# Attention probabilities of two key tiles stored side by side, with a new dealing of the maximum chunks

## The edit

Where a buffer holds two pieces (two key tiles that need different query columns), the second piece is now stored directly to the left of the first, in the score bank and in the buffer, instead of in its own query columns; the row of columns that they fill is put through one exponential a head instead of one a piece. The last two buffers of units 1 and 2 of every pair (indices 0 and 1 in `PLAN`), with 256 and 128 columns, become one buffer of 384, so that a phase is always one buffer. Matmuls, mask selects, and additions by GpSimd remain one for each piece. `phase_time` no longer counts the columns of a WEIGHED phase twice.

```diff
-def phase_time(pieces, role):
+def phase_time(pieces):
...
-    return scores + 0.0017 * columns * (2 if role == WEIGHED else 1) + 0.35
+    return scores + 0.0017 * columns + 0.35
...
 PLAN = [
-    [[((0,), TAKEN)], [((1,), TAKEN)], [((2,), POOLED), ((3,), POOLED)]],
-    [[((4,), TAKEN)], [((0,), TAKEN)], [((1,), POOLED)], [((2,), WEIGHED)], [((5,), POOLED)], [((3,), WEIGHED)],
-     [((6,), POOLED), ((7,), POOLED)]],
...
+    [((0,), TAKEN), ((1,), TAKEN), ((2, 3), POOLED)],
+    [((4,), TAKEN), ((0,), TAKEN), ((1,), POOLED), ((2,), WEIGHED), ((5,), POOLED), ((3,), WEIGHED),
+     ((6, 7), POOLED)],
...
+            at = pieces[-1][4] - (end - start) if pieces else start
+            assert at >= 0 and (pieces or end == TG)
+            pieces.append((key, start, mid, end, at))
...
             def exponents(gs, h):
...
                 if gs >= 4 and h == 0:
 
-                    act.wait_ge(weighed, slots[gs - 4][1] + 1)
-                    if slots[gs - 4][3] != WEIGHED:
+                    act.wait_ge(weighed, gs - 3)
+                    if slots[gs - 4][2] != WEIGHED:
                         act.wait_ge(added, added_by[gs - 4])
                 tile = gs * QPG + h
                 act.wait_ge(scores_done, tile + 1)
-                for key, start, mid, end in pieces:
-                    last = act.activation(probs[gs % 4][:, h, start:end], ps_s[tile % 3][:, start:end], ACT.Exp)
-                last.then_inc(exp_done, 1)
+                cols = slice(pieces[-1][4], TG)
+                act.activation(probs[gs % 4][:, h, cols], ps_s[tile % 3][:, cols], ACT.Exp).then_inc(exp_done, 1)
...
-                for key, start, mid, end in pieces:
-                    mm = pe.matmul(ps_s[tile % 3][:, start:end], kp[w // UPB % 2][0:3 * HD + 1, key * P:(key + 1) * P],
+                for key, start, mid, end, at in pieces:
+                    mm = pe.matmul(ps_s[tile % 3][:, at:at + end - start], kp[w // UPB % 2][0:3 * HD + 1, key * P:(key + 1) * P],
                                    qp[w % 4][0:3 * HD + 1, h, start:end], start=True, stop=True)
```

More of the change, by code:

```diff
@@ L583, in products @@
     return mm
-def phase_time(pieces, role):
-    columns = sum(end - start for _, start, _, end in pieces)
-    scores = sum(4 * max(0.118, 0.00045 * (end - start)) for _, start, _, end in pieces)
-    return scores + 0.0017 * columns * (2 if role == WEIGHED else 1) + 0.35
+def phase_time(pieces):
+    columns = sum(end - start for _, start, _, end, _ in pieces)
+    scores = sum(4 * max(0.118, 0.00045 * (end - start)) for _, start, _, end, _ in pieces)
+    return scores + 0.0017 * columns + 0.35
 def chunk_time(unit, tl, h, seg):
@@ L604, in place_maxima @@
         first_at.append(len(times))
-        times += [sum(phase_time(*slot) for slot in phase) - 0.35 * (len(phase) - 1) for phase in phases[w % UPB]]
+        times += [phase_time(pieces) for pieces, _ in phases[w % UPB]]
     began = [0.0, *itertools.accumulate(times)]
@@ L642 @@
 PLAN = [
-    [[((0,), TAKEN)], [((1,), TAKEN)], [((2,), POOLED), ((3,), POOLED)]],
-    [[((4,), TAKEN)], [((0,), TAKEN)], [((1,), POOLED)], [((2,), WEIGHED)], [((5,), POOLED)], [((3,), WEIGHED)],
-     [((6,), POOLED), ((7,), POOLED)]],
[L646 to L649, removed]
+    [((0,), TAKEN), ((1,), TAKEN), ((2, 3), POOLED)],
+    [((4,), TAKEN), ((0,), TAKEN), ((1,), POOLED), ((2,), WEIGHED), ((5,), POOLED), ((3,), WEIGHED),
+     ((6, 7), POOLED)],
+    [((8,), TAKEN), ((4,), TAKEN), ((7,), POOLED), ((5,), WEIGHED), ((3,), POOLED), ((6,), WEIGHED),
+     ((9, 0), POOLED), ((10, 1), WEIGHED), ((11, 2), POOLED)],
+    [((12,), TAKEN), ((11,), TAKEN), ((7,), POOLED), ((8,), WEIGHED), ((9,), POOLED), ((10,), WEIGHED),
+     ((13, 4), POOLED), ((3,), WEIGHED), ((14, 5), POOLED), ((15, 6), WEIGHED)],
 ]
@@ L657, in phases_of @@
     steps = {step[0]: step for step in steps_of(unit)}
-    phases = [[([steps.pop(key) for key in keys], role) for keys, role in phase] for phase in PLAN[unit]]
+    phases = []
+    for keys, role in PLAN[unit]:
+        pieces = []
+        for key in keys:
+            _, start, mid, end = steps.pop(key)
+            at = pieces[-1][4] - (end - start) if pieces else start
+            assert at >= 0 and (pieces or end == TG)
+            pieces.append((key, start, mid, end, at))
+        phases.append((pieces, role))
     assert not steps
-    first, second = phases[0][0], phases[1][0]
+    first, second = phases[0], phases[1]
     assert first[1] == second[1] == TAKEN and first[0][0][1:3] == (0, TG) and second[0][0][3] == TG
@@ L678, in attend @@
     unit_of = [w for w in range(UNITS) for _ in PHASES[w % UPB]]
[L679 to L685, removed]
+    slots = [(w, *PHASES[w % UPB][k - phase0[w]]) for k, w in enumerate(unit_of)]
     chunk0 = [0, *itertools.accumulate(len(CHUNKS[w % UPB]) for w in range(UNITS))]
     def keys_of(piece, role):
-        key, start, mid, end = piece
+        key, start, mid, end, at = piece
         return slice(P // 2 if mid == start and role == WEIGHED else 0, P)
     def is_fixed(w, piece, role):
-        key, start, mid, end = piece
+        key, start, mid, end, at = piece
         return key >= (w % UPB) * TPG or end > mid and keys_of(piece, role).start == 0
     fix0 = [0, *itertools.accumulate(sum(is_fixed(w, piece, role) for piece in pieces)
-                                    for w, _, pieces, role in slots)]
+                                    for w, pieces, role in slots)]
     adds, added_by = 0, []
-    for gs, (w, k, pieces, role) in enumerate(slots):
+    for gs, (w, pieces, role) in enumerate(slots):
         if role == TAKEN:
-            if gs == slot0[w]:
-                adds += 1 if slots[gs + 1][2][0][1] == 0 else 2
+            if gs == phase0[w]:
+                adds += 1 if slots[gs + 1][1][0][1] == 0 else 2
         elif role == POOLED:
@@ L841, in put_row @@
                 if w >= 4:
-                    sp.wait_ge(scores_done, slot0[w - 3] * QPG)
+                    sp.wait_ge(scores_done, phase0[w - 3] * QPG)
                 sp.dma_start(qp[w % 4][3 * HD:3 * HD + 1].bitcast(F32), max_row[w % 2][:].bitcast(F32)
@@ L877, in _ @@
                         if w + 3 < UNITS:
-                            sp.wait_ge(scores_done, slot0[w] * QPG)
+                            sp.wait_ge(scores_done, phase0[w] * QPG)
                             load_q(w + 3)
@@ L928, in fix @@
             def fix(gs):
-                w, _, pieces, role = slots[gs]
+                w, pieces, role = slots[gs]
                 if fix0[gs + 1] > fix0[gs]:
@@ L938, in fix @@
                     if key >= (w % UPB) * TPG:
-                        p = probs[gs % 4][:, :, start:start + P]
+                        p = probs[gs % 4][:, :, at:at + P]
                         pool.affine_select(out=p, in_=p, compare_op=ALU.is_ge, fill=0.0, base=0,
@@ L943, in fix @@
                     else:
-                        p = probs[gs % 4][:, :, mid:end]
+                        p = probs[gs % 4][:, :, at + mid - start:at + end - start]
                         pool.affine_select(out=p, in_=p, compare_op=ALU.is_ge, fill=0.0, base=-BLOCK,
@@ L947, in fix, with add_first_two @@
                                            ).then_inc(fix_done, 1)
-            def add(gs):
-                w, _, pieces, role = slots[gs]
-                count = added_by[gs - 1] if gs else 0
+            def add_first_two(gs):
+                w = slots[gs][0]
                 into = total[w % 2]
[L954 to L964, removed]
+                start = slots[gs + 1][1][0][1]
+                if w >= 2:
+                    pool.wait_ge(weighed, phase0[w - 1] + 2)
+                pool.wait_ge(exp_done, (gs + 2) * QPG)
+                pool.wait_ge(fix_done, fix0[gs + 2])
+                pool.tensor_tensor(into[:, :, start:TG], probs[gs % 4][:, :, start:TG],
+                                   probs[(gs + 1) % 4][:, :, start:TG], ALU.add).then_inc(added, 1)
+                if start > 0:
+                    pool.tensor_copy(into[:, :, 0:start], probs[gs % 4][:, :, 0:start]).then_inc(added, 1)
@@ L965, in add @@
+            def add(gs, n):
+                w, pieces, _ = slots[gs]
+                _, start, _, end, at = pieces[n]
+                into = total[w % 2][:, :, start:end]
+                if n == 0:
                     pool.wait_ge(exp_done, (gs + 1) * QPG)
                     pool.wait_ge(fix_done, fix0[gs + 1])
[L967 to L982, removed]
+                pool.wait_ge(added, added_by[gs - 1] + n)
@@ new lines, in add @@
+                pool.tensor_tensor(into, into, probs[gs % 4][:, :, at:at + end - start], ALU.add).then_inc(added, 1)
+            fix(0)
+            for k, (w, pieces, role) in enumerate(slots):
+                parts = len(pieces) if role == POOLED else 0
+                before = parts - 1 if w % UPB < 2 and parts > 1 else parts
+                for n in range(before):
+                    add(k, n)
```

(70 more changed lines are left out.)

## The program it belongs to

```python
bmask = (kb <= qb) & ((qb - kb < LOCAL_BLOCKS) | ((kb + 1) % VERT_STRIDE == 0))   # blocks of 64
emask &= i[:, None] >= i[None, :]
...
scores = jnp.einsum('bqhd,bkhd->bhqk', q, k) * SM_SCALE
scores = jnp.where(mask[None, None], scores, jnp.finfo(scores.dtype).min)
probs = jax.nn.softmax(scores, axis=-1)
ctx = jnp.einsum('bhqk,bkhd->bqhd', probs, v).reshape(B, S, HIDDEN)
```

## Where the time went without the edit

| what | before |
|---|---|
| median of 3 runs, us | 3205.73 (3204.58 to 3209.26) |
| profiled execution, us | 3207.39 |
| its span in the profile, us | 3205.7 |
| mean granted TensorE clock, share of full speed | 0.984 |
| exponentials, first to last start, us from the span's start | 631.0 to 2302.1 |
| busy over the span: TensorE, VectorE, ScalarE, GpSimd | 97%, 64%, 42%, 53% |
| exponentials, count and busy us | 2368, 971.6 |

### One profiled run, no edit

One profiled execution on the slowest core, in us unless ns is written; L12 is line 12 of the kernel. 1 busy time (PEld: TensorE's weight loads), 2 busy tenths in 40 slices (PEclk: granted clock), 3 DMA queues, 4 the chain that ended last, 5 costly groups with the idle time before them and its releaser, 6 DMA issues. The chain is left out here.

```text
span 3205.7 us, 51451 instructions
## 1 busy us (share of the span) xinstructions
PE 3099.3 (97%) x18656; PEld 2165.6 (68%) x18656; DVE 2036.1 (64%) x4894; ACT 1355.8 (42%) x3047; POOL 1703.9 (53%) x1043
## 2 busy tenths in 40 slices
PE   6999999799999999999999999999879999999997
PEld 5888888555555555555555555555468888889886
DVE  7677776576666667666666666666345555555554
ACT  3222222146666666666666666666511111112111
POOL 2222222168888887878887887878712222222221
PEclk9999999789999999999999999999999999999998
DMA  5333332413212322223212321221163222232231
GB/s 180 120 112 127 133 107 81 129 39 79 62 37 69 81 58 61 60 69 78 54 46 68 82 65 45 69 68 49 48 211 79 79 79 79 79 79 79 80 79 40
DMA packets 213901, 259.90 MB, mean 81 GB/s; under 512 B 48144, under 2 KB 131472, under 8 KB 213648
## 3 DMA queue, kind: packets, MB, share of 16 engines
q1 hardware_dynamic: 213648, 256.61, 28.3%
HBM read 165.78 MB, written 90.24 MB: 80 GB/s over the span
## 5 line engine op out<-in xcount | busy, mean ns | idle before, releaser
L1029 ACT ACTIVATE probs<-ps_s 128x512 f32<-128x512 f32 (+3 forms) x2368 | 971.6, 498 | 501.8 <-PE ps_s L1155 439.2
L970 POOL TENSOR_TENSOR total<-total,probs 128x2048 f32<-128x2048 f32 (+6 forms) x288 | 809.7, 2811 | 24.6 <-POOL total L970 3.0
L1155 PE MATMUL ps_s<-qp,kp 97*128 97x512 f32 (+3 forms) x2368 | 763.9, 371 | 10.9 <-DMA qp<-max_row 4.5
L1155 PEld LDWEIGHTS ps_s<-qp,kp 97*128 97x128 f32 x2368 | 420.3, 190 | 313.9 <-ACT probs L1029 187.0
L1078 DVE CUSTOM_DVE_ANT_0 masked<-ps_d,mask_diag 128x512 bf16<-128x512 f32 (+3 forms) x686 | 432.3, 636 | 193.2 <-PE ps_d L1123 175.6
L1123 PE MATMUL ps_d<-kp,qp 96*128 96x512 f32 (+3 forms) x1196 | 468.5, 399 | 20.5 <-DMA ident_sb<-ident_dram 16.5
L1174 PE MATMUL ps_o<-probs,v_a 128*32 128x512 f32 (+7 forms) x4736 | 474.7, 493 | 5.4 <-POOL probs L945 4.4
L1082 DVE TENSOR_REDUCE part_max<-ps_d 128x1 f32<-128x512 f32 (+1 forms) x510 | 316.7, 621 | 163.8 <-PE ps_d L1123 161.3
L1382 POOL TENSOR_TENSOR rstd<-var_eps,minus_half_f 128x1 f32<-128x1 f32 x96 | 52.9, 551 | 552.8 <-DVE var_eps L1454 552.8
L324 POOL TENSOR_TENSOR swapped<-swapped,cos_sin 128x512 f32<-128x512 f32 x80 | 128.9, 1611 | 351.4 <-DVE swapped L413 351.4
L940 POOL TENSOR_SCALAR_AFFINE_SELECT probs<-probs 128x512 f32<-128x512 f32 x256 | 162.6, 638 | 275.7 <-ACT probs L1029 275.5
(11 more groups left out here) (136 smaller groups left out, 5252.5 us busy)
## 6 DMA issues: line engine op xcount, KB each, us to landing
qp<-q_hi SPq DMA_DIRECT2D x128, 256.0 KB, 4.0
xin<-x_dram SPq DMA_DIRECT2D x32, 512.0 KB, 4.2
q_hi<-hi SPq DMA_DIRECT2D x64, 256.0 KB, 2.0
q_lo<-lo SPq DMA_DIRECT2D x64, 256.0 KB, 2.4
qp<-q_lo SPq DMA_DIRECT2D x64, 256.0 KB, 4.6
o_all<-o_sb SPq DMA_DIRECT2D x64, 256.0 KB, 3.5
ctx_t<-o_all SPq DMA_DIRECT2D x32, 512.0 KB, 6.4
inv<-inv_sums SPq DMA_DIRECT2D x128, 128.0 KB, 6.1
```

Source lines behind the costliest of these rows:

```text
L970: pool.tensor_tensor(into[:, :, start:end], into[:, :, start:end], probs[gs % 4][:, :, start:end], ALU.add).then_inc(added, 1)
L1029: last = act.activation(probs[gs % 4][:, h, start:end], ps_s[tile % 3][:, start:end], ACT.Exp)
L1155: mm = pe.matmul(ps_s[tile % 3][:, start:end], kp[w // UPB % 2][0:3 * HD + 1, key * P:(key + 1) * P], qp[w % 4][0:3 * HD + 1, h, start:end ...
```

## Timing with the edit

New time over old: 0.990, so faster.

The changed kernel takes 3173.73 us (median of 4 runs, 3172.98 to 3174.21), against 3205.15 us for the kernel before in the same session: 31.4 us less, a ratio of 0.990 with a 95% interval of 0.9883 to 0.9917.

A forecast was written before the change was run, and what follows sets the result against it. TensorE, busy 398.21 of 400 us amid the attention, was taken as the bound, with waits inside phases. Merged buffers (perhaps 11 us) and the ring (some 5) made 16: 3205.7 - 16, about 3190 us, range 3162 to 3216.

The forecast's parts named there:

- it would be faster: Whole kernel: predicted 3190 us from 3205.7, with chances of 0.64 for faster, 0.18 for the same, 0.18 for slower.
- no other engine bounds the stage on average: Attention: TensorE busy 398.21 of 400 us, ScalarE 255.54, VectorE 272.33, GpSimd 327.34; waits lie within phases, hidden by modelled matmul ends.
- shifts chunks from WEIGHED phases to the other 20: New dealing over each pair's 29 phases: may fill waits for ScalarE or cost; counted as nothing in the likeliest case.
- The slower case: Short-burst phases: VectorE, 0.68 us a maximum, falls behind; an extra 0.1 us in 320 phases is 32 us, giving 3222 us.
- The two merged buffers: Twice a pair, 16 pairs: four exponentials for eight save 0.47 us where scores wait for ScalarE; 15 us at most, perhaps 11.
- the buffer ring: Four buffers reach one phase further, sparing the next unit's exponential a wait for GpSimd's total: about 0.35 us, some 5 over 16 pairs.
- A buffer's second exponential costs 0.04 us a phase: The 6 two-piece phases of longer units: ScalarE takes 2.10 us against 2.06 with single exponentials, so saving them brings about nothing.

## Looking back

### Why the prediction was right in direction and half the size

The main cause is the new dealing of chunks, which the prediction counted as nothing. Alone, put into the kernel before, it took the time from 3207.3 to 3188.5 us, 18.7 us, where the whole change brought 31.4. A chunk is a matmul into one of three PSUM banks that VectorE must empty; the chunks lie in the stretch between two bursts of value matmuls, and a burst is long where a WEIGHED phase also sums with ones. The dealing works for the larger part through VectorE. In a stretch of five or six chunks behind a short burst TensorE waits for VectorE to empty a bank, 2.30 us a pair in all before and 1.40 with the new dealing; a pair had ten such stretches and now has two, and the chunks cost less where they go. With every maximum taken over half its columns these waits were gone, the kernel before ran 38.9 us faster (amid the attention all of the gain lies behind short bursts), and the new dealing then brought only 7.2 us. What these 7.2 us are is not shown.

The prediction, point by point:

- That it would be faster: right. That no other engine bounds the stage on average, but waits lie inside the phases under matmuls that show as busy: right, and it is where the gain was. With 44 more matmuls in the same 400 us amid the attention, the busy time was 1 us lower.
- The dealing "shifts chunks from WEIGHED phases to the other 20", and might let VectorE fall behind in those with a short burst, counted as nothing in sum: this is the step that failed, as it brought 18.7 us. A phase's chunks stand ahead of its own burst, so those dealt to a WEIGHED phase run behind the short burst of the phase before it. Counting its columns twice had given it more chunks, and so had filled just those stretches. The change took them from 4.62 to 4.06 chunks a stretch and from 54.24 to 50.37 us a pair, and the other stretches paid back 1.84 us of these 3.87. The slower case that the prediction feared was the state of the kernel before; its 3222 us also lay outside the range given, which ended at 3216.
- The two merged buffers bring 11 us, and the buffer ring, which reaches one phase further, 5: this term was mis-sized. Merged buffers and single exponentials together brought 3.4 us with the old dealing. The eight short exponentials did become four, 1.64 to 1.83 us for 2.15, and the next unit's exponential no longer waited for GpSimd's copy. But that wait was gone with the new dealing alone as well, so no run shows what the ring is worth. And GpSimd's chain in the first unit (addition 3.5 us, copy 0.6, two selects 1.2) ends hardly earlier, 5.4 to 5.5 us after the merged buffer's first exponential in most pairs where it was 5.6, and TensorE now waits for it at the values, 0.16 us in most pairs and 0.57 with the old dealing: the wait moved to another place. With the new dealing, merging while keeping two exponentials a head took the time from 3188.5 to 3180.1 us, 8.4 us, all of it in the second unit.
- Merging and single exponentials together, on top of the new dealing, took the time from 3188.5 to 3173.7 us: 14.8 us (13 by the ratios), close to the 16 forecast for this change without the dealing. That is luck. Of these 14.8, 8.4 come from merging, where 16 were expected, and the rest from single exponentials, which were counted as nothing in the longer units.
- A buffer's second exponential costs 0.04 us a phase: wrong, because the rows compared were not of equal width. The buffers of two pieces hold 448 columns and not 512. From the starts of exponentials that follow each other directly, one of 448 columns takes 440 ns in the trace after, and a pair of 256 and 192 took 264 + 210 = 474 ns before, so a second exponential cost some 35 to 50 ns a head, 0.14 to 0.2 us a phase. It counts only where the stretch ends in a wait for the exponential, or for the mask select that GpSimd makes behind it: with six chunks in it, one stretch that holds such scores took 3.29 us before and 3.30 with the single exponentials; with four chunks it took 2.92 us with two and 2.84 with one. The Trainium skill, "Perfetto Trace Analysis", section "Optimizing Scalar/DVE Operations", states about 51 ns for ScalarE on PSUM as the access overhead of each instruction, and that grouping helps if the engine is saturated. The trace agrees with the first, with 35 to 50 ns a head. The engine as a whole was not saturated here, with 252 us busy of 400; grouping helped all the same, 5 to 7 us with the new dealing.

So the parts are not additive: 18.7 and 3.4 us alone make 22, together they are 31.4. With the old dealing the three full stretches around buffers of two pieces kept their times with single exponentials (3.29 to 3.30, 3.44 to 3.44, 3.78 to 3.79 us): chunks in them waited for VectorE, 0.24 to 0.31 us each stretch before the change, and at their end the values waited neither for ScalarE nor for GpSimd. With the new dealing no chunk waits in them; two of the three end in a wait for GpSimd's select and one in a wait for ScalarE, 0.24 to 0.57 us, and single exponentials gained 0.35 us a pair there. At the second unit's merged buffer the merging gained only 0.23 us with five chunks, as 0.28 us of waits for VectorE came up in place of the shorter wait for ScalarE, and 0.54 us with four, where none did. As long as VectorE's wait held the full stretches, faster exponentials brought little there; the dealing uncovered what the other parts were worth.

Whether the place behind a long burst is good in itself was tried too: with still more chunks moved there (5.00 a step for 4.33), the kernel took 3185.7 us, 12 us more than the changed one. That speaks for the number of chunks that a stretch already holds as what sets the price, behind either kind of burst.

### What to carry to other kernels

Where filler work is dealt over phases by an assumed time of each, work out behind which burst the filler really stands, and price it by the engine that consumes it as well as by the engine that issues it. Before an instruction's fixed cost is read from two rows, make sure that they do the same number of columns. A part of a change that brings next to nothing alone can be worth more beside another part (3.4 and 14.8 us here), so time the parts in both settings.

### What the runs showed of the hardware that was not expected

ScalarE's exponentials overlap: one of 512 columns shows a median duration of 598 ns in the trace after, and the next starts after 478. A split in two therefore costs far less than the durations of the parts suggest (384 and 64 columns in the trace before: 498 and 245 ns long, but about 386 and 103 ns from start to start).
